# Attention block on one NeuronCore: moving GpSimd's scale, shift and divide past its selects

## Chip, cores and metric

The kernel runs on 1 core of one Trainium2 chip. The metric is the device time of one execution in microseconds (us).

## What is computed

The input is two sequences of 2048 tokens with 256 features. In order: six modulation vectors from a small conditioning input; LayerNorm, scale and shift; causal sliding-window attention (16 heads of 16, window 128); a gated residual; a second LayerNorm with scale and shift; then a shared feed-forward network and one of 8 routed ones; a gated residual. Cut to what matters here:

```python
h = _layernorm(x, axis=-1) * (1 + ca) + sa
x = x + ga * attention(h, Wq, Wk, Wv, Wo)
h = _layernorm(x, axis=-1) * (1 + cb) + sb
x = x + gb * ffn(h, ...)          # shared + the expert with the largest logit h @ Wg

# attention, per head and per chunk of 128 queries, keys of the chunk before and of this one
band = (j >= i + 1) & (j <= i + W)
attn = softmax(where(band, q @ k2.T / sqrt(16), -inf));  out = attn @ v2
```

## The kernel before, in words

All 4096 tokens are taken in 32 chunks of 128. A first stage (lines 281 to 508) makes queries, keys and values and stores them in HBM. The attention stage (`attend`, line 544) then walks through the chunks, and the rest of the program is feed-forward tiles on TensorE. Only the attention stage is touched.

`attend` is software-pipelined by hand. One list of steps, k = 4c + p, drives every engine: c is the chunk and p, from 0 to 3, is the quad of four heads; in this document "step 1" to "step 4" of a chunk are p = 0 to 3. Each engine runs its own list in order and meets the others only at semaphores. What one step does, with n the number of a quad:

- TensorE (lines 1290 to 1332): transposes the probabilities of quad k, weighs values by the probabilities of quad k-2 (`weigh`, lines 1165 to 1184, output `o_ps`), in step 1 the output projection (line 1195, `rows_ps`), in step 3 the transpose of the rows `h` (line 1189), then scores of quad k+3 (line 1133, `s_ps`), in step 4 the transpose of `att` (line 1189).
- ScalarE (lines 761 to 854): exponentials of quad k+1 (line 770), a high part `pt` of quad k (line 800), in step 3 also the low part of the quad before (line 803), in step 1 the normalised row `xn` (line 807), in step 3 the copy `h_t` (line 828), and in the last chunks a piece of the shared weights (`w_hi`, line 813).
- VectorE (lines 1040 to 1111): in steps 1 and 3 the sums of half of the heads and their reciprocals (lines 880 and 882, semaphore `o_used`), the low part of quad k-1 unless ScalarE has it (line 872), joining the two key windows of quad k+2 (line 862) and its row maximum (line 867), in step 2 the residual and its statistics (lines 887, 891), in step 3 the variance (line 896) and, for the first four chunks of rows only, `s_h_lo` (line 903), in step 4 the negated values of the next chunk, `v_minus` (line 1038), and in the last chunks `w_lo` (line 1066).
- GpSimd (lines 689 to 759): in each step `select_prev` of quad k-1, one masked copy of 128 x 1024 fp16 (line 701, `pt_prev`), on which `weigh` of that quad waits. Besides: `divide` in steps 1 and 3 (line 744: att is att_raw times the inverse sums, waits for `o_used`), `modulate` in step 2 (line 733 multiplies `xn` by the scale, line 735 adds the shift into `h`), `rstd_first` in step 3 (lines 711 to 713) and `rstd_rest` in step 4 (lines 719 to 724), small one-column instructions that each wait for the one before.
- SyncE issues the loads of the next chunks and, after `h_ready`, the store of the rows `h`.

So GpSimd's list over one chunk is: select of quad 4c-1 and divide (step 1); select of 4c, multiply, add (step 2); select of 4c+1, divide, rstd_first (step 3); select of 4c+2, rstd_rest (step 4). The text calls the selects A, B, C and D by their step. C waits for ScalarE's line 803, the other three for VectorE's line 872. The rows of chunk c-3 are modulated while chunk c is scored.

Of the kernel before, what the change touches and what calls it, by code (L numbers as in the profile page):

```python
# [26 lines left out]
ALU = mybir.AluOpType  # L27
# [5 lines left out]
B, S, D = 2, 2048, 256  # L33
# [6 lines left out]
CHUNKS = T // P  # L40
# [496 lines left out]
def at_least(eng, sem, n):  # L537


    if n > 0:  # L540
        eng.wait_ge(sem, n)


def attend(nc, g, dram, t, p_sems):
# [18 lines left out]
    xn = t.sb("xn2", [P, D])  # L563
# [19 lines left out]
    s = {n: t.sem("a_" + n) for n in names}  # L583
    QUADS_ALL = QUADS * CHUNKS

    def steps():


        for k in range(LAST_STEP):
            yield (k, *divmod(k, QUADS))  # L590
# [6 lines left out]
    def rest_on_pe(n):  # L597


        return n % QUADS == 1  # L600

    def rests(n):


        return (n + QUADS - 1) // QUADS
# [5 lines left out]
    def live(n):  # L611
        return 0 <= n < QUADS_ALL

    def inside(c, back=0):


        return back <= c < CHUNKS + back
# [71 lines left out]
    def pool(pool):  # L689
        OWN = 9  # L690

        def select_prev(n):

            slot = n % RING
            if rest_on_pe(n):
                pool.wait_ge(s["act_lo_done"], rests(n))
            else:
                pool.wait_ge(s["dve_lo_done"], n + 1 - rests(n))
            at_least(pool, s["pv_done"], n - 2)
            at_least(pool, s["prev_done"], n)  # L700
            nc.gpsimd.affine_select(  # L701
                out=pt_prev[:, slot].rearrange("p s h t -> p (s h) t"),
                in_=pt[:, slot].rearrange("p s h t -> p (s h) t"),
                compare_op=ALU.is_gt, fill=0.0, base=0, pattern=[[0, 8], [-1, P]],
                channel_multiplier=1).then_inc(s["prev_done"], 1)

        def rstd_first(c):

            order = OwnOrder(pool, s["pool_own"], OWN * (c - 2))
            pool.wait_ge(s["var_ready"], c - 1)  # L710
            order.step(nc.gpsimd.tensor_tensor(newv[:], mean_var[:, 1:2], g.eps[:, 0:1], ALU.add))
            order(nc.gpsimd.tensor_tensor(rstd[:], newv[:], g.minus_half[:, 0:1], ALU.pow))
            order.step(nc.gpsimd.tensor_tensor(newv[:], newv[:], g.minus_half[:, 0:1], ALU.mult))
            assert order.n == 3

        def rstd_rest(c):

            order = OwnOrder(pool, s["pool_own"], OWN * (c - 2) + 3)
            order.step(nc.gpsimd.tensor_tensor(newt[:], rstd[:], rstd[:], ALU.mult))
            order.step(nc.gpsimd.tensor_tensor(newt[:], newt[:], newv[:], ALU.mult))  # L720
            order.step(nc.gpsimd.tensor_tensor(newt[:], newt[:], g.three_halves[:, 0:1], ALU.add))
            order.step(nc.gpsimd.tensor_tensor(rstd[:], rstd[:], newt[:], ALU.mult))
            order.step(nc.gpsimd.tensor_tensor(newv[:], mean_var[:, 0:1], rstd[:], ALU.mult))
            nc.gpsimd.tensor_tensor(minus_mean[:], g.zeros[:, 0:1], newv[:], ALU.subtract
                                    ).then_inc(s["rstd_ready"], 1)
            assert order.n == 5

        def modulate(c):

            r, batch = c % RING, (c - 3) // (CHUNKS // B)  # L730
            order = OwnOrder(pool, s["pool_own"], OWN * (c - 3) + 8)
            pool.wait_ge(s["xn_ready"], c - 2)
            order.step(nc.gpsimd.tensor_tensor(xn[:], xn[:], g.scale_b[:, batch], ALU.mult))
            at_least(pool, h_out[r], 16 * ((c - 3) // RING))
            nc.gpsimd.tensor_tensor(h[:, r], xn[:], g.shift_b[:, batch],
                                    ALU.add).then_inc(s["h_ready"], 1)
            assert order.n == 1

        def divide(c, half):

            pool.wait_ge(s["o_used"], 2 * c + half + 1)
            if half == 0:
                at_least(pool, s["att_transposed"], c)
            nc.gpsimd.tensor_tensor(
                att[:, half], att_raw[:, half], inverse[:, half].unsqueeze(2).broadcast_to([P, PAIRS, HD]),
                ALU.mult).then_inc(s["att_ready"], 1)

        pool.wait_ge(g.pad_out, 16 * 2)
        for k, c, p in steps():
            if live(k - 1):  # L750
                select_prev(k - 1)
            if p in (0, 2) and inside(c, 1):
                divide(c - 1, p // 2)
            if p == 1 and inside(c, 3):
                modulate(c)
            if p == 2 and inside(c, 2):
                rstd_first(c)
            if p == 3 and inside(c, 2):
                rstd_rest(c)
# [354 lines left out]
    def tensor(pe):  # L1114
# [176 lines left out]
        for k, c, p in steps():  # L1291
# [37 lines left out]
            if LIST_AT < k <= LIST_AT + CHUNKS // PART:  # L1329
                list_tokens(k - LIST_AT - 1)  # L1330

    return sync, pool, scalar, vector, tensor, s


# [477 lines left out]
```

## Time and profile before

| | us |
|---|---|
| median of 3 runs (lowest, highest) | 1103.75 (1101.56, 1105.39) |
| the profiled execution | 1103.47 |
| its span, first to last instruction | 1101.9 |
| mean granted TensorE clock, share of full speed | 0.983 |

Busy time over the span: TensorE 1028.4 us (93%), VectorE 786.1 (71%), ScalarE 599.2 (54%), GpSimd 539.7 (49%).

How to read the views. In the chain of waits a row is start, length (both us), engine, tile and line; it is followed back from the last instruction to what released each. In a timeline a row is start, length, engine, line, operation, output and input; a bracket gives the idle time before it and who ended it. Recorded lengths overlap a little: on VectorE a dependent-free instruction starts up to 0.1 us ahead of the recorded end of the one before, so work back to back is measured from start to start. In the table of windows a row is the stretch, its length, then busy us and (count) for PE, PEld, DVE, ACT and POOL, the granted clock, the DMA share and GB/s. PE is TensorE, PEld its weight load, DVE VectorE, ACT ScalarE, POOL GpSimd.

### The profile page before, as it was taken

What the parts mean: (1) busy time and instruction counts of PE and PEld (TensorE: products, weight loads), DVE (VectorE), ACT (ScalarE), POOL (GpSimd) and SP (SyncE); (2) the same over time, 40 slices, a digit from 0 to 9 for tenths busy, and PEclk for the clock granted to TensorE, in tenths of its full rate; (3) what the DMA queues carried; (4) which work ended last, traced back from release to release, by engine and by line L of the source; (5) the groups of instructions that cost most, each with busy time, mean ns of one, the idle gap of its engine ahead of it and who ended that gap; (6) DMA issues with size and microseconds to landing.
All of it is one profiled execution on the core that took longest, in us unless ns stands there. A gap on an engine that the chain in (4) does not pass through costs nothing.

```text
span 1101.9 us, 29880 instructions
## 1 busy us (share of the span) xinstructions
PE 1028.4 (93%) x10693; PEld 956.4 (87%) x10694; DVE 786.1 (71%) x1738; ACT 599.2 (54%) x1617; POOL 539.7 (49%) x1046
## 2 busy tenths in 40 slices
PE   4889798999999997888999999999999999999995
PEld 4887576777777776888999999999999999999995
DVE  5997899999899998456654544447577766757553
ACT  3665578888788887422533333335355554635332
POOL 5664278888788887500010000033556555456442
PEclk9999899999999998998999999999999999999998
DMA  5999745455775550040140001014143244141110
GB/s 163 312 312 299 230 124 149 139 162 162 224 198 158 159 153 26 25 153 21 40 144 30 29 30 40 30 40 154 50 152 130 82 160 162 48 162 40 54 44 29
DMA packets 137632, 132.59 MB, mean 120 GB/s; under 512 B 9904, under 2 KB 126640, under 8 KB 137520
## 3 DMA queue, kind: packets, MB, share of 16 engines
q1 hardware_dynamic: 125856, 92.84, 27.8%
q0 software_dynamic: 11664, 38.28, 9.8%
q8 instruction: 68, 1.11, 0.4%
q14 instruction: 44, 0.36, 0.1%
HBM read 89.66 MB, written 41.42 MB: 119 GB/s over the span
## 4 chain that ended last, share of the span: by engine, by line
PE 66%; POOL 11%; DVE 10%; issue 7%; ACT 5%; DMA 0%; POOLq 0%; DVEq 0%; ACTq 0%
PE s_ps L514 12%; PE s_ps L515 12%; PE s_ps L516 12%; POOL pt_prev L701 5%; PE pt_ps L1564 3%; PE pt_ps L1566 3%; PE pt_ps L1565 3%; PE pt_ps L1243 3%; PE pt_ps L1245 3%; PE pt_ps L1244 3%; DVE s_ps L862 3%; PE rows_ps L1195 2%; DVE neg_max L867 2%; ACT probs L770 2%; PE s_ps L1133 2%
## 5 line engine op out<-in xcount | busy, mean ns | idle before, releaser
L514 PE MATMUL s_ps<-s_h_hi,w_lo 128*128 128x256 f32 x1152 | 323.8, 281 | 1.5 <-issue 1.2
L515 PE MATMUL s_ps<-s_h_lo,w_hi 128*128 128x256 f32 x1152 | 322.1, 280 | 0.0
L516 PE MATMUL s_ps<-s_h_hi,w_hi 128*128 128x256 f32 x1152 | 321.5, 279 | 0.0
L514 PEld LDWEIGHTS s_ps<-s_h_hi,w_lo 128*128 128x128 f32 x1152 | 217.3, 189 | 2.1 <-issue 2.1
L515 PEld LDWEIGHTS s_ps<-s_h_lo,w_hi 128*128 128x128 f32 x1152 | 216.9, 188 | 0.1
L516 PEld LDWEIGHTS s_ps<-s_h_hi,w_hi 128*128 128x128 f32 x1152 | 216.6, 188 | 0.0
L143 POOL TENSOR_TENSOR scrap<-scrap 128x1 f32<-128x1 f32 x130 | 41.5, 326 | 310.0 <-DVE s_h_lo L909 159.5
L701 POOL TENSOR_SCALAR_AFFINE_SELECT pt_prev<-pt 128x1024 f16<-128x1024 f16 x128 | 142.3, 1112 | 53.4 <-DVE pt L872 26.7
L770 ACT ACTIVATE probs<-s_ps,neg_max 128x128 f32<-128x128 f32 x512 | 145.7, 371 | 18.7 <-DVE neg_max L867 17.4
L1474 ACT ACTIVATE gelu<-s_ps 128x256 f32<-128x256 f32 x160 | 61.0, 382 | 172.3 <-PE s_ps L516 170.7
L818 ACT ACTIVATE gelu<-s_ps 128x256 f32<-128x256 f32 x128 | 49.2, 384 | 186.1 <-PE s_ps L516 186.0
L921 DVE TENSOR_TENSOR a<-gelu,s_ps 128x256 f32<-128x256 f32 x128 | 53.9, 421 | 133.3 <-ACT gelu L818 132.1
L1503 DVE TENSOR_TENSOR a<-gelu,s_ps 128x256 f32<-128x256 f32 x160 | 66.9, 418 | 75.0 <-ACT gelu L1474 75.0
L1179 PE MATMUL o_ps<-v_win,pt 128*128 128x49 bf16 x512 | 82.9, 186 | 21.1 <-DVE inverse_sums L882 13.3
L862 DVE COPY_PREDICATED s_ps<-pick,s_ps 128x512 f32<-128x512 uint32 x128 | 87.6, 684 | 13.0 <-PE s_ps L1133 12.5
L867 DVE TENSOR_REDUCE neg_max<-s_ps 128x4 f32<-128x512 f32 x128 | 88.5, 691 | 4.4
L1564 PE MATMUL pt_ps<-w_hi,a_lo 128*128 128x256 f32 x320 | 91.2, 285 | 0.0
L1566 PE MATMUL pt_ps<-w_hi,a_hi 128*128 128x256 f32 x320 | 89.4, 279 | 0.0
L1565 PE MATMUL pt_ps<-w_lo,a_hi 128*128 128x256 f32 x320 | 89.4, 279 | 0.0
L1179 PEld LDWEIGHTS o_ps<-v_win,pt 128*128 128x128 f16 x512 | 52.1, 102 | 39.9 <-issue 22.3
L1148 PE MATMUL pt_ps<-ident,probs 128*128 128x128 f32 x512 | 84.4, 289 | 1.6 <-DVE pt L872 1.6
L1180 PE MATMUL o_ps<-v_win,pt 128*128 128x49 bf16 x512 | 82.4, 185 | 0.0
(245 smaller groups left out, 3189.9 us busy)
## 6 DMA issues: line engine op xcount, KB each, us to landing
w_raw_next<-in_W POOLq DMA_DIRECT2D x21, 1024.0 KB
qk_scratch<-qk_hilo SPq DMA_DIRECT2D x16, 1024.0 KB, 4.5
q_stack<-qk_scratch SPq DMA_DIRECT2D x128, 128.0 KB, 2.9
k_stack<-qk_scratch SPq DMA_DIRECT2D x128, 128.0 KB, 2.9
v_scratch<-v_rows SPq DMA_DIRECT2D x16, 400.0 KB, 2.8
v_win<-v_scratch SPq DMA_DIRECT2D x32, 200.0 KB, 3.3
x_res<-in_x SPq DMA_DIRECT2D x16, 256.0 KB, 3.0
h_rows_scratch<-h SPq DMA_DIRECT2D x32, 128.0 KB, 2.7
```

What stands on the lines that cost most here:

```text
L514: nc.tensor.matmul(out, l_lo, r_hi, start=(i == 0), stop=False)
L515: nc.tensor.matmul(out, l_hi, r_lo, start=False, stop=False)
L516: last = nc.tensor.matmul(out, l_hi, r_hi, start=False, stop=(i == n - 1))
L701: nc.gpsimd.affine_select(out=pt_prev[:, slot].rearrange("p s h t -> p (s h) t"), in_=pt[:, slot].rearrange("p s h t -> p (s h) t"), compa ...
L770: ins = nc.scalar.activation(probs[:, slot, i], own[:, i], ACT.Exp, bias=neg_max[:, slot, i:i + 1])
L862: nc.vector.copy_predicated(own, pick, prev).then_inc(s["joined_ready"], 1)
L867: nc.vector.tensor_reduce(neg_max[:, n % RING, :], quad(n)[0], AX.X, ALU.max, negate=True).then_inc(s["max_ready"], 1)
L1148: ins = nc.tensor.transpose(pt_ps[:, n % 2, i * P:(i + 1) * P], probs[:, n % RING, i], g.ident[:])
L1179: nc.tensor.matmul(out, pt[:, slot, 1, i], own, start=True, stop=False)
L1564: nc.tensor.matmul(out, a_lo[:, k, cols], w_hi, start=(k == 0), stop=False)
L1565: nc.tensor.matmul(out, a_hi[:, k, cols], w_lo, start=False, stop=False)
L1566: ins = nc.tensor.matmul(out, a_hi[:, k, cols], w_hi, start=False, stop=(k == KF - 1))
```

## The change

GpSimd's list of one chunk is put in another order; no instruction is added or removed. `modulate` is split: the multiply goes to the end of step 1, the add ahead of the select of step 2 (B), and `divide` of the second half ahead of the select of step 3 (C). As nothing lies between them, the multiply and the add stay neighbours. The new list is: A, divide, multiply (step 1); add, B (step 2); divide, C, rstd_first (step 3); D, rstd_rest (step 4). The add's wait for the multiply is now written as a wait on the same semaphore at the head of `shift_row`.

```diff
-        def modulate(c):
-
-            r, batch = c % RING, (c - 3) // (CHUNKS // B)
+        def scale_row(c):
+
+            batch = (c - 3) // (CHUNKS // B)
             order = OwnOrder(pool, s["pool_own"], OWN * (c - 3) + 8)
             pool.wait_ge(s["xn_ready"], c - 2)
-            order.step(nc.gpsimd.tensor_tensor(xn[:], xn[:], g.scale_b[:, batch], ALU.mult))
+            order(nc.gpsimd.tensor_tensor(xn[:], xn[:], g.scale_b[:, batch], ALU.mult))
+            assert order.n == 1
+
+        def shift_row(c):
+
+            r, batch = c % RING, (c - 3) // (CHUNKS // B)
+            pool.wait_ge(s["pool_own"], OWN * (c - 2))
             at_least(pool, h_out[r], 16 * ((c - 3) // RING))
             nc.gpsimd.tensor_tensor(h[:, r], xn[:], g.shift_b[:, batch],
                                     ALU.add).then_inc(s["h_ready"], 1)
-            assert order.n == 1
...
         for k, c, p in steps():
+            if p == 2 and inside(c, 1):
+                divide(c - 1, 1)
+            if p == 1 and inside(c, 3):
+                shift_row(c)
             if live(k - 1):
                 select_prev(k - 1)
-            if p in (0, 2) and inside(c, 1):
-                divide(c - 1, p // 2)
-            if p == 1 and inside(c, 3):
-                modulate(c)
+            if p == 0 and inside(c, 1):
+                divide(c - 1, 0)
+            if p == 0 and inside(c, 3):
+                scale_row(c)
             if p == 2 and inside(c, 2):
                 rstd_first(c)
```

## Rows read from the trace of the kernel before

**Rows 1.** The page, the chain that ended last, share of the span by engine.
```profile
PE 66%; POOL 11%; DVE 10%; issue 7%; ACT 5%; DMA 0%; POOLq 0%; DVEq 0%; ACTq 0%
```
**Rows 2.** Table of windows, 100 us in the middle of the attention stage.
```profile
300.00:400.00 100.00, 96.65 (x1513) 77.80 (x1510) 96.55 (x199) 84.39 (x261) 88.87 (x180) 1.00 0.63 177
```
**Rows 3.** Chain of waits over one chunk of the attention stage.
```profile
307.76 1.09 POOL pt_prev L701
308.85 0.37 POOL att L744
...
310.23 1.21 POOL pt_prev L701
...
315.42 0.88 ACT probs L770 x3
...
317.34 1.09 POOL pt_prev L701
```
**Rows 4.** Timeline of GpSimd over the same part of a chunk.
```profile
314.30 1.09 POOL L701 TENSOR_SCALAR_AFFINE_SELECT pt_prev<-pt 128x1024 f16<-128x1024 f16 x1
315.35 0.74 POOL L733 TENSOR_TENSOR xn<-xn,scale_b 128x256 f32<-128x256 f32 x1
316.17 0.73 POOL L735 TENSOR_TENSOR h<-xn,shift_b 128x256 f32<-128x256 f32 x1
317.34 1.09 POOL L701 TENSOR_SCALAR_AFFINE_SELECT pt_prev<-pt 128x1024 f16<-128x1024 f16 x1 [0.45 <-ACT pt L803]
318.40 0.41 POOL L744 TENSOR_TENSOR att<-att_raw,inverse_sums 128x128 f32<-128x128 f32 x1
...
319.81 1.20 POOL L701 TENSOR_SCALAR_AFFINE_SELECT pt_prev<-pt 128x1024 f16<-128x1024 f16 x1
```
**Rows 5.** Timeline of VectorE over the same chunk.
```profile
312.86 0.68 DVE L872 TENSOR_TENSOR pt<-pt_ps,pt 128x512 f16<-128x512 f32 x1
313.69 0.70 DVE L862 COPY_PREDICATED s_ps<-pick,s_ps 128x512 f32<-128x512 uint32 x1 [0.15 <-PE s_ps L1133]
...
319.70 0.36 DVE L1038 TENSOR_SCALAR v_minus<-v_win 128x800 bf16<-128x800 bf16 x1
```
**Rows 6.** Timeline of all engines near 139 us.
```profile
139.00 1.09 POOL L701 TENSOR_SCALAR_AFFINE_SELECT pt_prev<-pt 128x1024 f16<-128x1024 f16 x1
...
139.31 1.00 DVE L1038 TENSOR_SCALAR v_minus<-v_win 128x800 bf16<-128x800 bf16 x1
```
**Rows 7.** Timeline of all engines, one of the four chunks that have line 903.
```profile
168.19 0.43 DVE L903 TENSOR_TENSOR s_h_lo<-h_t,s_h_hi 128x256 fp32r<-128x256 f32 x1 [0.49 <-ACT h_t L828]
...
168.53 0.68 DVE L872 TENSOR_TENSOR pt<-pt_ps,pt 128x512 f16<-128x512 f32 x1
...
169.88 1.09 POOL L701 TENSOR_SCALAR_AFFINE_SELECT pt_prev<-pt 128x1024 f16<-128x1024 f16 x1
...
170.46 0.74 DVE L1038 TENSOR_SCALAR v_minus<-v_win 128x800 bf16<-128x800 bf16 x1
```
**Rows 8.** Timeline of VectorE, line 1038: first and last chunks of each even stretch.
```profile
149.28 0.36 DVE L1038 TENSOR_SCALAR v_minus<-v_win 128x800 bf16<-128x800 bf16 x1
...
201.48 0.36 DVE L1038 TENSOR_SCALAR v_minus<-v_win 128x800 bf16<-128x800 bf16 x1
...
268.54 0.36 DVE L1038 TENSOR_SCALAR v_minus<-v_win 128x800 bf16<-128x800 bf16 x1
...
290.96 0.36 DVE L1038 TENSOR_SCALAR v_minus<-v_win 128x800 bf16<-128x800 bf16 x1
...
415.48 0.36 DVE L1038 TENSOR_SCALAR v_minus<-v_win 128x800 bf16<-128x800 bf16 x1
```
**Rows 9.** Timeline of VectorE where the weight pieces begin.
```profile
419.49 0.77 DVE L1066 TENSOR_TENSOR w_lo<-shared_raw,w_hi 128x512 fp32r<-128x512 f32 x1 [1.18 <-ACT w_hi L813]
```
**Rows 10.** Timeline of ScalarE, the row that the multiply needs.
```profile
312.97 0.60 ACT L807 ACTIVATE xn<-x_res,minus_mean,rstd 128x256 f32<-128x256 f32 x1 [0.18 <-POOL minus_mean L724]
```
**Rows 11.** Timeline of TensorE, first matmul of the quad that waits for B.
```profile
316.62 0.18 PE L1179 MATMUL o_ps<-v_win,pt 128*128 128x49 bf16 x1
```

## The prediction

> **What bounds the kernel now.** I read the page first: the chain that ended last is two thirds TensorE, with GpSimd at 11% and VectorE at 10% [rows 1]. The kernel as a whole is therefore bound by TensorE's feed-forward tiles, and GpSimd can only matter where it stands in the chain, which is the attention stage. The table of windows says how full that stage is: in 100 us VectorE is busy 96.6 us, TensorE 96.7, GpSimd 88.9, ScalarE 84.4, at a granted clock of 1.00 [rows 2]. Nearly everything is full, so whatever delays one engine soon delays all.
>
> The chain of waits then shows one chunk as a loop of 9.58 us, from one select C at 307.76 to the next at 317.34 [rows 3]. C, the divide (0.37), rstd_first and D (from 310.23) follow each other on GpSimd; the end of D lets TensorE weigh its quad, project and score; VectorE joins and takes the maximum; ScalarE makes the exponentials and the two parts of pt; and the second of these releases the next C. The divide is on this loop, and in front of C GpSimd stands idle for 0.45 us [rows 4]. On the face of it the change takes 0.37 us per chunk off the loop and puts it into an idle slot.
>
> The timeline of VectorE speaks against that. In a chunk it has one gap only: line 872 starts at 312.86 and is recorded for 0.68, yet the join behind it starts at 313.69, 0.83 later, released by TensorE's scores [rows 5]. Work back to back starts about 0.08 before the recorded end of the row ahead, that is about 0.60 later, so the gap is 0.23 us. Everything else of VectorE's chunk is back to back: its own work is 9.58 - 0.23 = 9.35 us. No order of GpSimd's can bring a chunk below that, and anything over 0.23 us that is added to VectorE makes the chunk longer.
>
> **What the change adds to VectorE.** v_minus, in step 4, takes 0.36 us, and D is the select near it. Now v_minus starts at 319.70 and D at 319.81 [rows 4, 5]: v_minus is ahead by 0.11 us, and D is the one that is longer, 1.20 instead of 1.09. Where D is ahead, it is the other way round: D at 139.00, v_minus at 139.31, and v_minus takes 1.00 us [rows 6]; D at 169.88, v_minus at 170.46, and it takes 0.74 [rows 7]. Both end at the same distance from D's start: 139.31 + 1.00 - 139.00 = 1.31, and 170.46 + 0.74 - 169.88 = 1.32. So v_minus doesn't slow down in proportion; it stands until about 0.96 us after D's start and then runs its 0.36. The Trainium skill gives the reason, in SBUF — State Buffer, section Who interferes with whom: VectorE in a two-port mode and GpSimd want one pair of ports, and the one that issues first keeps it. By that rule, the trace agrees in both orders.
>
> The change decides who is first. C starts where line 803 releases it, and that stays so (below). With the divide gone from behind it, D starts 0.36 us earlier (the 0.37 of [rows 3], less rounding): at 319.45 instead of 319.81 [rows 4], if C is at 317.34. VectorE reaches v_minus back to back from the join, at 319.70 as before. The select is now ahead by 0.25 us. v_minus then ends at 319.45 + 1.32 = 320.77 instead of 320.06, 0.71 us later. VectorE's work becomes 9.35 + 0.71 = 10.06 us per chunk, and its gap of 0.23 us vanishes. The chain of the changed chunk is: C, rstd_first, D, the blocked v_minus, VectorE back to back to the join, ScalarE, C. **Per chunk: 10.06 - 9.58 = +0.48 us.**
>
> The same skill section says that the loser is blocked for the whole instruction. Read on the recorded length, v_minus would start at 319.45 + 1.09 and end at 320.90, which makes +0.61 per chunk; the two measured distances of 1.31 and 1.32 say 0.13 less, and I go by these.
>
> **The rest of the change, part by part.** Multiply and add: 0.82 and 0.73 us [rows 4], now ahead of B. B would start about 1.5 us later than it does, at 314.30 + 1.52 = 315.82 if GpSimd were as full as now, and end at 316.91, while TensorE begins on that quad at 316.62 [rows 11]: late by some 0.35 us. But with 10.06 us per chunk GpSimd has more slack. Its own list is 9.58 - 0.45 = 9.13 us [rows 4], so it reaches B 0.9 us earlier before C than that, and B ends before it is wanted. Cost 0; the cover is the time that VectorE's block gives, and without the block this term would be felt (first rival). The multiply now waits for xn earlier: xn ends at 313.57 [rows 10], A and the first divide keep GpSimd until 314.30, so nothing waits: 0. Behind a late multiply would stand B, C and D. The divide ahead of C waits for VectorE's reciprocal, the same event that TensorE waits for at 316.62 [rows 11]; from then it needs 0.36 and is done near 317.0, ahead of C at 317.34: 0. TensorE's later transpose of att gets it earlier, not later. No DMA is issued by GpSimd here; SyncE's store of h waits for the add, which ends earlier, so that queue is not held: 0. The added wait of the add on the multiply is the old one written elsewhere: 0.
>
> **How many chunks.** v_minus stands at 201.48 and 268.54, 7 periods of 9.58 apart, and at 290.96 and 415.48, 13 periods apart [rows 8]; at 9.58 they are all short. That is 8 + 14 = 22 events. The last, at 415.48, runs into a wait of 1.18 us for w_hi, behind GpSimd's rstd_rest, which ends earlier now [rows 9]; I count nothing for it. 21 x 0.48 = **+10.1 us**. One more at 149.28 [rows 8] in an earlier even chunk: +0.71 less the gap, **+0.5**. The stretch between 268.54 and 290.96, 3.3 us longer than two periods, is the one with the extra mask products; the event within it is already a long one. I count 0.
>
> In the four chunks with line 903 it goes the other way. There v_minus is blocked already, 0.74 against 0.36. D will wait for line 872 alone, which ends at 168.53 + 0.68 = 169.21, and for rstd_first, moved 0.36 or more forward: D starts between 169.3 and 169.5, lets go 0.96 later, at 170.2 to 170.5, and v_minus comes at 170.46 [rows 7]. It is about free, and VectorE, which has no gap there but the one at line 903, gains 0.35 each: **-1.4 us**.
>
> Sum: 10.1 + 0.5 - 1.4 = +9.2 us on the profiled execution of 1103.47, which makes 1112.7. The median shown is 0.28 higher, so 1112.9 on its scale; I say **1112.8**. The unknown is the block. From below: the collision could cost the 0.38 of the chunks now blocked at 170.46, less the gap 0.23, so 0.15 x 21 = 3.2, with the other terms +2.3: 1106. From above: 0.61 by the recorded length of the select, 21 x 0.61 = 12.8, with the others +11.9: 1115.7. I take +0.48, because distances from D's start agree within 0.01 although the two lengths differ by 0.26. For the last two chunks, where weight pieces stand between, I take 0 and allow 1 us either way.
>
> **Rivals.** First, **faster**: v_minus keeps its place ahead of D. Then the loop loses the divide, 9.58 - 0.37 = 9.21, and VectorE's 9.35 binds. B's lateness of 0.35 gives back up to half of the gain of 0.23, so each chunk gains 0.12 to 0.23, and 22 of them 2.6 to 5.1 us: near 1100. It happens if VectorE reaches v_minus at least 0.25 us earlier against C, or D is held up by as much. For it: the margin is only a quarter of a microsecond. Against it: VectorE has no gap between the join and v_minus, and from the join to C runs one unbroken chain, so the distance of v_minus from C cannot shrink; it is 2.36 us in the chunk shown (319.70 - 317.34). Only a late C (GpSimd late by 0.25) would turn it, and GpSimd gets slack, not load.
>
> Second, **no change**: D is held to its old time by something I count as early, such as the low part of its quad on line 872, or only part of the chunks flip. Then the gains and blocks cancel: 1103.75, give or take 3.3 (0.3%, about what a measurement of this kernel tells from no change).
>
> Third, **slower still**: the block holds for the select's whole recorded length, or B becomes late after all and delays TensorE's transposes and ScalarE behind them. 1115 to 1117.
>
> Fourth, the change does not do what it says: multiply and add stay neighbours, so the split of modulate is a plain move of both. That costs nothing and is in the sum.
>
> **How the numbers follow.** Forecast 0.78; third rival 0.06; no change 0.08; faster 0.08. The predicted time is the forecast's. The range runs from 1106.5, just over the low bound of the block, to 1116, which takes in most of the third rival. Slower by over 0.3% (above 1107.1): 0.84; within: 0.08; faster: 0.08.
>
> **What would show it.** In the timeline of VectorE v_minus should be near 1.07 us in the even chunks instead of 0.36, and near 0.36 to 0.4 in the chunks with line 903. The chunk should be 10.06 us between two v_minus, the join should show no wait for TensorE, and D should start 2.11 us after C, 0.25 ahead of v_minus. GpSimd should be idle for 0.9 us of a chunk. The forecast is wrong if v_minus is still 0.36 us, if a chunk is at or below 9.58 us, or if B's end releases TensorE.

## The result

The changed kernel takes 1111.55 us (median of 9, 1108.29 to 1116.1) against 1104.15 for the kernel before (median of 9, 1101.56 to 1105.39): a ratio of 1.006 with a 95% interval of 1.0043 to 1.0078. It is slower by 7.4 us, where 9 were forecast.

### The profile page after: what moved, and what is told of

It reads as the page before. It is cut to its first block, busy times and chain, and to the rows that moved or that the text cites. A ratio compares the mean times of both kernels' runs of the same rounds, so it can differ in the third digit from the quotient of the medians.

```text
span 1106.7 us, 29880 instructions
## 1 busy us (share of the span) xinstructions
PE 1024.2 (93%) x10693; PEld 953.5 (86%) x10694; DVE 797.9 (72%) x1738; ACT 598.4 (54%) x1617; POOL 539.8 (49%) x1046
## 4 chain that ended last, share of the span: by engine, by line
PE 65%; DVE 20%; issue 8%; POOL 5%; ACT 1%; DMA 0%; POOLq 0%; DVEq 0%; SPq 0%; ACTq 0%
PE s_ps L514 12%; PE s_ps L515 12%; PE s_ps L516 12%; DVE s_ps L871 5%; DVE neg_max L876 4%; PE pt_ps L1573 3%; PE pt_ps L1575 3%; PE pt_ps L1574 3%; DVE pt L881 3%; DVE att_raw L889 3%; PE pt_ps L1252 3%; PE pt_ps L1254 3%; PE pt_ps L1253 3%; PE s_ps L1142 1%; POOL v_rows L371 1%
## 5 line engine op out<-in xcount | busy, mean ns | idle before, releaser
L143 POOL TENSOR_TENSOR scrap<-scrap 128x1 f32<-128x1 f32 x130 | 38.6, 303 | 310.9 <-DVE s_h_lo L918 159.1
```

## The profile after

The page's chain by engine and the table of windows, the stretch that [rows 2] shows for before:

```profile
PE 65%; DVE 20%; issue 8%; POOL 5%; ACT 1%; DMA 0%; POOLq 0%; DVEq 0%; SPq 0%; ACTq 0%
```
```profile
300.00:400.00 100.00, 92.30 (x1448) 74.85 (x1445) 98.28 (x191) 80.72 (x250) 85.11 (x171) 1.00 0.62 172
```

VectorE's part of the chain went from 10% to 20%, GpSimd's from 11% to 5% [rows 1]. In the attention stage TensorE, ScalarE and GpSimd were each busy some 4% less in 100 us, as a chunk takes longer, while VectorE's busy time rose from 96.6 to 98.3: it now bounds the stage.

One chunk on GpSimd, which answers to [rows 4] (B, divide, C, D, and then C of the next chunk):

```profile
308.15 1.09 POOL L701 TENSOR_SCALAR_AFFINE_SELECT pt_prev<-pt 128x1024 f16<-128x1024 f16 x1
309.74 0.41 POOL L749 TENSOR_TENSOR att<-att_raw,inverse_sums 128x128 f32<-128x128 f32 x1 [0.50 <-DVE inverse_sums L891]
310.51 1.09 POOL L701 TENSOR_SCALAR_AFFINE_SELECT pt_prev<-pt 128x1024 f16<-128x1024 f16 x1 [0.37 <-ACT pt L812]
...
312.62 1.09 POOL L701 TENSOR_SCALAR_AFFINE_SELECT pt_prev<-pt 128x1024 f16<-128x1024 f16 x1
313.68 0.30 POOL L719 TENSOR_TENSOR newt<-rstd 128x1 f32<-128x1 f32 x1
...
320.54 1.09 POOL L701 TENSOR_SCALAR_AFFINE_SELECT pt_prev<-pt 128x1024 f16<-128x1024 f16 x1 [0.37 <-ACT pt L812]
```

and on VectorE, which answers to [rows 5, 8]:

```profile
306.29 0.68 DVE L881 TENSOR_TENSOR pt<-pt_ps,pt 128x512 f16<-128x512 f32 x1
306.88 0.68 DVE L871 COPY_PREDICATED s_ps<-pick,s_ps 128x512 f32<-128x512 uint32 x1
...
312.88 1.05 DVE L1047 TENSOR_SCALAR v_minus<-v_win 128x800 bf16<-128x800 bf16 x1
313.85 0.55 DVE L889 TENSOR_REDUCE att_raw<-o_ps 128x128 f32<-128x384 f32 x1
...
322.90 1.05 DVE L1047 TENSOR_SCALAR v_minus<-v_win 128x800 bf16<-128x800 bf16 x1
```

Read them together. C at 310.51, D at 312.62: 2.11 us, where it was 2.47. v_minus comes at 312.88, 0.26 us behind D, and is 1.05 us long. It ends 1.31 us after D's start (312.88 + 1.05 - 312.62). The join behind line 881 starts 0.59 later, with no wait for TensorE: the gap of 0.23 us is gone. From one v_minus to the next it is 10.02 us instead of 9.58. GpSimd stands idle for 0.50 + 0.37 us.

B, at 308.15, ends at 309.24. TensorE begins on its quad at 309.80, and what releases it is VectorE's reciprocal, not B:

```profile
309.80 0.18 PE L1188 MATMUL o_ps<-v_win,pt 128*128 128x49 bf16 x1 [0.16 <-DVE inverse_sums L891]
```

In a chunk with line 903 (now 912), against [rows 7], it is the other way. D starts at 169.06 and v_minus at 170.00, so D leads by 0.94 us where it led by 0.58; by then it hardly holds v_minus up any more, and v_minus is 0.37 us long for 0.74. The 0.36 us between the two leads are the divide that no longer stands ahead of D. The subtraction of line 903 also meets GpSimd, in both kernels alike: it lengthened the divide of before to 0.66 us (0.41 elsewhere), and it lengthens the first small instruction of rstd_first now to 0.46 (0.19 elsewhere). Before, then after on GpSimd and on VectorE:

```profile
168.22 0.66 POOL L744 TENSOR_TENSOR att<-att_raw,inverse_sums 128x128 f32<-128x128 f32 x1
```
```profile
167.75 0.46 POOL L711 TENSOR_TENSOR newv<-mean_var,eps 128x1 f32<-128x1 f32 x1
...
169.06 1.09 POOL L701 TENSOR_SCALAR_AFFINE_SELECT pt_prev<-pt 128x1024 f16<-128x1024 f16 x1
```
```profile
167.73 0.43 DVE L912 TENSOR_TENSOR s_h_lo<-h_t,s_h_hi 128x256 fp32r<-128x256 f32 x1 [0.49 <-ACT h_t L837]
...
170.00 0.37 DVE L1047 TENSOR_SCALAR v_minus<-v_win 128x800 bf16<-128x800 bf16 x1
```

**Where the time is.** The view of the tile gelu gives the first and last of the 128 shared tiles' activations, before and after:

```profile
L818 ACT ACTIVATE gelu<-s_ps x128: 384/384/387, 446.8 to 739.6; 128x256 f32<-128x256 f32 x128
```
```profile
L827 ACT ACTIVATE gelu<-s_ps x128: 383/384/387, 453.9 to 743.6; 128x256 f32<-128x256 f32 x128
```

The attention stage ends 7.1 us later. Of these the shared tiles take 3.1 less in this one execution (289.7 against 292.8) and the rest 0.8 more, so that the spans differ by 4.8 only. In the window from 460 to 600 us the granted clock is 0.96 before and 0.99 after, at nearly the same busy time of TensorE. The medians, 7.4 us apart, do not show this return: the profiled execution of the changed kernel, at 1108.29, is the fastest of its nine. That the clock is the cause was not tested.

The 7.1 us by the starts of v_minus: even stretches, 201.48 to 268.54 and 290.96 to 415.48 before, became 199.91 to 270.08 and 292.83 to 423.15, that is 20 periods of 10.02 for 9.58, +8.9. The stretch with the mask products between them is 22.75 for 22.42, +0.3; the early even chunk at 149.28 +0.4; the four chunks with line 903 -1.5. What came before that early chunk is 0.5 shorter, and what lies behind the last even chunk 0.6 shorter. Of the 0.5, 0.16 is the same effect as with line 903: v_minus of the chunk at 139 was blocked already [rows 6], and with D earlier it is 0.84 us long for 1.00. The other 0.37 lies ahead of the first v_minus (117.75 for 118.12). What made this and the 0.6 is open (more below).

## The experiments

Theory (order): the divide, taken from between C and D, lets D start ahead of v_minus, and v_minus then stands until the select lets go. Rival (late B): multiply and add, now ahead of B, make TensorE late. The first four runs tell these apart. Each run was measured beside runs of the kernel before (median 1104.51 us for e1 to e4, 1104.06 for e5 to e8), and the ratio given is to these; it is estimated from all runs of both, with its 95% interval, and is not the quotient of the medians.

**Only the divide moved (e1_divide_only).**

```diff
+            if p == 2 and inside(c, 1):
+                divide(c - 1, 1)
             if live(k - 1):
                 select_prev(k - 1)
-            if p in (0, 2) and inside(c, 1):
-                divide(c - 1, p // 2)
+            if p == 0 and inside(c, 1):
+                divide(c - 1, 0)
```

> Only the divide of the second half moves ahead of C; multiply and add stay behind B. Theory (order): D starts 0.36 us earlier against v_minus, so v_minus is the one that waits: 1.05 us long, 10.03 us per chunk in the even stretches, and the whole time is that of the changed kernel within 2 us, near 1111. Rival (late B): the slowdown comes from multiply and add standing ahead of B; with these left where they were, VectorE's 9.35 to 9.45 us per chunk bind and the time is 1099 to 1102.

Measured: 1109.11 us, 1.0061 of before (1.0036 to 1.0087). The table of windows is that of the changed kernel, and so are D and v_minus:

```profile
300.00:400.00 100.00, 92.47 (x1450) 74.95 (x1448) 98.28 (x190) 80.87 (x250) 85.64 (x170) 1.00 0.64 183
```
```profile
346.23 1.09 POOL L701 TENSOR_SCALAR_AFFINE_SELECT pt_prev<-pt 128x1024 f16<-128x1024 f16 x1
```
```profile
346.49 1.05 DVE L1040 TENSOR_SCALAR v_minus<-v_win 128x800 bf16<-128x800 bf16 x1
...
356.52 1.05 DVE L1040 TENSOR_SCALAR v_minus<-v_win 128x800 bf16<-128x800 bf16 x1
```

The same 0.26 us between D and v_minus, and the same mean of 10.02 us per chunk (10.03 between these two rows). The divide alone makes the whole loss; the rival falls.

**Only multiply and add moved (e2_modulate_only).** The changed kernel with the divide back behind C:

```diff
-            if p == 2 and inside(c, 1):
-                divide(c - 1, 1)
             if p == 1 and inside(c, 3):
                 shift_row(c)
             if live(k - 1):
                 select_prev(k - 1)
-            if p == 0 and inside(c, 1):
-                divide(c - 1, 0)
+            if p in (0, 2) and inside(c, 1):
+                divide(c - 1, p // 2)
```

> Only multiply and add move ahead of B; the divide stays behind C. Theory (order): D keeps its distance of 2.47 us from C, v_minus stays ahead or nearly so (B's lateness of 0.35 us can push the join and with it v_minus by 0.13 us, past D's 0.11 us lag, in some chunks); the time is 1103 to 1107, well below the changed kernel. Rival (late B): the whole loss is here, 1110 to 1112, with TensorE waiting for B in every chunk.

Measured: 1105.8 us, 1.0008 (0.9994 to 1.0022), no difference that can be measured in the total. The trace shows one all the same: 9.68 us per chunk as a mean (349.85 - 340.18 = 9.67 in the rows below), 0.10 more than before. B starts at 345.85, ends at 346.94, and TensorE waits for it:

```profile
347.00 0.20 PE L1186 MATMUL o_ps<-v_win,pt 128*128 128x49 bf16 x1 [0.44 <-POOL pt_prev L701]
```

So the lateness of B is real where no block gives GpSimd slack, but small. How much of the 0.10 is its own this run does not tell, since D is also 0.10 us longer than before; e3 and e7 below give it without the collision. Here D and v_minus meet almost at one moment:

```profile
340.19 1.30 POOL L701 TENSOR_SCALAR_AFFINE_SELECT pt_prev<-pt 128x1024 f16<-128x1024 f16 x1
```
```profile
340.18 0.36 DVE L1045 TENSOR_SCALAR v_minus<-v_win 128x800 bf16<-128x800 bf16 x1
...
349.85 0.36 DVE L1045 TENSOR_SCALAR v_minus<-v_win 128x800 bf16<-128x800 bf16 x1
```

v_minus is ahead by 0.01 us (0.00 to 0.02 in the other chunks of this kind) and keeps its 0.36, D is stretched to 1.30. So the smallest lead was enough for v_minus; how D fares with a lead as small no run shows, its smallest here is 0.25 us. That agrees with the rule of the Trainium skill, SBUF — State Buffer, section Who interferes with whom, that the order of issue decides who of the two is blocked.

**The collision taken away (e3_after_negate_later).** The changed kernel with v_minus in step 1 of its own chunk, on VectorE as before:

```diff
                 low(k - 1)
+            if p == 0 and inside(c):
+                negate_values(c)
             if live(k + 2):
                 join(k + 2)
                 row_max(k + 2)
-            if k == 0:
-                negate_values(0)
-            if p == 3 and inside(c + 1):
-                negate_values(c + 1)
```

> The changed kernel with v_minus moved on VectorE from step 4 to step 1 of its own chunk, behind line 881, where GpSimd has only one-column instructions. Theory (order): v_minus is 0.36 us again, VectorE's 9.35 us and B's lateness bind, 9.35 to 9.45 us per chunk instead of 10.03; the time is 1097 to 1101, below the kernel before. Rival (late B): v_minus is not the cause, 1109 to 1112 stays.

Measured: 1099.73 us, 0.9958 (0.9941 to 0.9975). v_minus is 0.36 us and a chunk 9.42 us:

```profile
347.87 0.36 DVE L1047 TENSOR_SCALAR v_minus<-v_win 128x800 bf16<-128x800 bf16 x1
...
357.28 0.36 DVE L1047 TENSOR_SCALAR v_minus<-v_win 128x800 bf16<-128x800 bf16 x1
```

No instruction was added or dropped, and the kernel went from 7 us slower than before to 4 us faster. The next run shows what of this the move of v_minus brings by itself.

**The same move in the kernel before (e4_before_negate_later).** The diff is that of the last one, on the kernel before.

> The kernel before with the same move of v_minus and no other. Theory (order): D is no longer held by v_minus (1.09 instead of 1.20 us) and stands on the loop, so a chunk goes from 9.58 to 9.47 us, and the four early chunks gain 0.37 each: about 1100 to 1102. Rival: v_minus has no part in it, 1104.

Measured: 1100.64 us, 0.997 (0.9954 to 0.9987); 9.49 us per chunk as a mean (9.52 and 9.47 by turns), D at 364.11 and back to 1.09 us:

```profile
364.11 1.09 POOL L701 TENSOR_SCALAR_AFFINE_SELECT pt_prev<-pt 128x1024 f16<-128x1024 f16 x1
```
```profile
355.62 0.36 DVE L1038 TENSOR_SCALAR v_minus<-v_win 128x800 bf16<-128x800 bf16 x1
...
365.14 0.36 DVE L1038 TENSOR_SCALAR v_minus<-v_win 128x800 bf16<-128x800 bf16 x1
```

Even where v_minus was first, the collision cost about 0.1 us per chunk, then on GpSimd. With it gone the change is worth 9.49 - 9.42 = 0.07 us per chunk. The four kernels together show the cause: with v_minus in step 4 the change costs 0.45 us per chunk and 7.4 us in all, with v_minus in step 1 it costs nothing (1099.73 against 1100.64, intervals that overlap). The loss needs v_minus beside D, so the block is the cause.

**More work on GpSimd (e5_after_more_work).** The changed kernel with an idle product ahead of D, which delays D by about what the divide did. Its result is not used.

```diff
+            if p == 3 and inside(c, 1):
+                nc.gpsimd.tensor_tensor(g.room[:, 0:P], g.zeros[:, 0:P], g.zeros[:, P:2 * P], ALU.mult)
             if live(k - 1):
                 select_prev(k - 1)
```

> The changed kernel with one more instruction on GpSimd in each chunk, an idle product of 128 x 128 ahead of D (0.36 us, as long as the divide). Theory (order): D is back at 2.47 us behind C, v_minus is first again and 0.36 us long, a chunk takes 9.69 us as in the kernel where only multiply and add are moved, and the time falls from 1111 to 1104 to 1107 although GpSimd does more. Rival (GpSimd's load or the changed order itself): more work makes it slower still, 1112 to 1120.

Measured: 1107.49 us, 1.0033 (1.0016 to 1.0051), half a microsecond above the expected band; the interval touches that of the changed kernel, so the total alone doesn't settle it. The trace does:

```profile
348.30 0.46 POOL L760 TENSOR_TENSOR room<-zeros 128x128 f32<-128x128 f32 x1
348.71 1.24 POOL L701 TENSOR_SCALAR_AFFINE_SELECT pt_prev<-pt 128x1024 f16<-128x1024 f16 x1
```
```profile
338.97 0.36 DVE L1049 TENSOR_SCALAR v_minus<-v_win 128x800 bf16<-128x800 bf16 x1
348.64 0.36 DVE L1049 TENSOR_SCALAR v_minus<-v_win 128x800 bf16<-128x800 bf16 x1
```

v_minus, now 0.07 us ahead of D, is 0.36 us again and a chunk 9.67 us, against 10.02, with more to do on GpSimd. That rules out its load as the cause.

**Looking for a version that beats both.** Three more, all without the collision. Only the divide moved, v_minus in step 1 (e7_divide_negate_later; its edits are those shown for e1 and e3):

> Only the divide moved, and v_minus moved to step 1. Theory: collision gone and B on time, so VectorE's own 9.35 us per chunk bind, against 9.42 with multiply and add ahead of B: 1096 to 1099. Rival (the lateness of B costs nothing): the same 9.42 us.

Measured: 1098.28 us, 0.995 (0.9936 to 0.9964). v_minus repeats every 9.34 us, so VectorE's own 9.35 binds, and multiply and add ahead of B cost the 0.08 us that separate this from 9.42:

```profile
326.02 0.36 DVE L1040 TENSOR_SCALAR v_minus<-v_win 128x800 bf16<-128x800 bf16 x1
335.36 0.36 DVE L1040 TENSOR_SCALAR v_minus<-v_win 128x800 bf16<-128x800 bf16 x1
```

With v_minus on ScalarE instead, in step 4 behind the logits; VectorE keeps only that of chunk 0. On the changed kernel (e6_after_negate_scalar) and with only the divide moved (e8_divide_negate_scalar), the edit is:

```diff
+            if p == 3 and inside(c + 1):
+                act.wait_ge(v_in[(c + 1) % KRING], 16 * ((c + 1) // KRING + 1))
+                at_least(act, s["pv_done"], QUADS * (c + 1 - RING + 1))
+                nc.scalar.activation(v_minus[:, (c + 1) % RING], v_win[:, (c + 1) % KRING], ACT.Copy, scale=-1.0
+                                     ).then_inc(s["v_minus_ready"], 1)
...
-            if p == 3 and inside(c + 1):
-                negate_values(c + 1)
```

> The changed kernel with v_minus made by ScalarE in step 4, behind the logits, where ScalarE waits 0.81 us for TensorE. Theory (order, and VectorE full): the collision is gone and VectorE has 0.28 us less to do, so 9.2 to 9.4 us per chunk and 1094 to 1100. Rival (ScalarE becomes the bound, its 0.75 us don't fit in the wait): 9.5 us or more, 1102 and above.

Measured: 1097.73 us, 0.9946 (0.9926 to 0.9965), 9.37 us per chunk as a mean, by turns 9.43 and 9.31.

> Only the divide moved, and v_minus made by ScalarE in step 4. Theory: neither VectorE (9.07 us) nor B limits; the loop from C over D back to C, 9.58 - 0.37 = 9.21 us, or GpSimd's 9.13 us bind: 9.2 to 9.3 us per chunk, 1092 to 1097. Rival (ScalarE becomes the bound): 9.5 us or more, 1102 and above.

Measured: 1093.89 us, 0.9917 (0.9897 to 0.9938), the lowest of all, at 9.31 us per chunk. That is 0.1 over the 9.21 of the loop and just over the band of 9.2 to 9.3. v_minus takes 0.92 us on ScalarE, where an estimate of 0.75 stood (ScalarE's rows of 0.39 us for 256 and 0.62 for 512 columns would have given an estimate of about 0.9), more than the wait of 0.81 that it fills, and VectorE then waits for ScalarE's line 802. Which of these sets the 9.31 was not tested:

```profile
340.27 0.92 ACT L838 ACTIVATE v_minus<-v_win 128x800 bf16<-128x800 bf16 x1
341.25 0.39 ACT L842 ACTIVATE att_t<-rows_ps 128x256 f32<-128x256 f32 x1
...
349.59 0.92 ACT L838 ACTIVATE v_minus<-v_win 128x800 bf16<-128x800 bf16 x1
```
```profile
343.18 0.69 DVE L879 TENSOR_TENSOR pt<-pt_ps,pt 128x512 f16<-128x512 f32 x1 [0.16 <-ACT pt L802]
```

The lead over e7 is not explained by the trace in full. The medians are 4.4 us apart with intervals that just touch, but the attention stage ends only 1.4 us sooner (first gelu at 437.5 against 438.9): a chunk is 0.03 us shorter, and a chunk with line 903 takes 10.00 us for 10.28.

## Why the prediction was right, and where it was off

- **VectorE as the floor of a chunk.** Right. Without collision and with B on time a chunk takes 9.34 us (e7), forecast 9.35.
- **The divide leaves the loop, D starts 0.36 us earlier.** Right: 2.11 us behind C, as forecast, and C is still released by ScalarE's low part.
- **v_minus becomes the one that waits.** Right, and the distance from D's start, 1.31 us, is what the two rows of before gave. v_minus is 1.05 us long for a forecast of 1.07, a chunk 10.02 for 10.06. Taken over the select's whole recorded length it would have been 1.20, and 10.19 per chunk; the runs speak for the shorter one. That rules out the first half of the third rival, and TensorE's row at 309.80 the second.
- **Multiply and add cost nothing under the cover of the block; without it B's lateness is felt.** Both right. GpSimd's slack is 0.87 us for 0.9. Without the block TensorE waits for B (e2), and that costs 0.08 us per chunk (e3 against e7). Two small sums of this part do not come out as written: 0.82 and 0.73 make 1.55 and not 1.52, and 316.91 is 0.29 behind 316.62 and not 0.35. Nothing of the forecast hangs on them.
- **The four chunks with line 903.** -1.5 us for -1.4, by the mechanism named: D lets go by the time v_minus comes.
- **The count and the ends of the stage: the term that was off.** 21 x 0.48 = 10.1 was forecast for what came to 8.9 + 0.3. There are 20 full periods, at 0.45 each; the event counted as the 21st, at 268.54, opens the stretch with the mask products and brought 0.3. The ends of the stage, put at 0, came out 1.1 us shorter, half of it ahead of the early even chunk. The stage therefore grew by 7.1 us and not by 9.2. Both ends are within what differs from profile to profile: the first v_minus stands at 118.12 before, at 117.75 in the changed kernel and at 120.58 in e1, and from the last even v_minus to the first gelu it is 31.3 us before, 30.8 in the changed kernel and 31.5 in e1, where D and v_minus stand as in the changed kernel.
- **The faster rival** asked for 9.35 to 9.46 us per chunk with v_minus still ahead. Without any collision the changed kernel reaches 9.42 (e3) and 9.37 (e6); no run has v_minus just ahead of D with the divide gone. Its condition did not come about: the argument against it, that VectorE has nothing between the join and v_minus that could give way, held in every even chunk; D was 0.26 us ahead in the rows shown.

## What to carry over

An idle slot in front of an instruction is only half of what moving work into it does: list what then starts earlier, and which instruction of another engine it passes. Where an instruction of VectorE is seen to be longer beside one of GpSimd, as v_minus beside D, write down the starts of both to a hundredth of a microsecond: the one that starts second pays, and on the fuller engine it pays with the time of the whole stage. And before tuning one engine's order, see whether the fullest engine has a gap at all; here it was 0.23 us per chunk, and that was all that an order of GpSimd's could win.

## What the runs showed of the hardware

- In every collision shown here of v_minus (0.36 us alone) with the select D (1.09 alone) it is 1.31 to 1.32 us from the start of the first to the end of the second, in either order: 312.62 to 313.93 in the changed kernel with D first, and 1.31 and 1.32 in [rows 6] and [rows 7]; 319.70 to 321.01 before, 340.18 to 341.49 in e2 and 348.64 to 349.95 in e5 with v_minus first. The two lengths add up to 1.45, so the recorded length overstates the block by 0.14 us. Whether the first lets go early or the second has part of its work done while it waits, no run tells.
- A lead of 0.01 us (e2) was enough for v_minus to lose nothing. The select then was lengthened by 0.21 us, by 0.15 where v_minus led by 0.07 (e5) and by 0.11 where it led by 0.11 (before).
- Line 903, a subtraction of 128 x 256 fp32 values on VectorE, lengthened a GpSimd instruction that ran beside it by 0.25 us (0.66 for 0.41) and by 0.27 (0.46 for 0.19).
- Negating 128 x 800 bf16 values takes 0.92 us on ScalarE against 0.36 on VectorE, and still the kernel with it on ScalarE has the lowest median. ScalarE had a wait of 0.81 us in that place and VectorE was nearly full, which fits; how much of the lead comes of it is open.
